# Mixture of experts: outputs stored slot by slot and gathered per token, instead of scattered with an add

## The chip, the cores and the metric

The program runs on one core of a Trainium2 chip. The metric is device time in microseconds (us) for one execution of the whole program, as the median of several runs. Five engines work side by side on their own instruction streams: TensorE (PE; its weight loads are PEld), VectorE (DVE), ScalarE (ACT), GpSimd (POOL) and SyncE (SP), which here only issues DMAs. Sixteen DMA engines move the data that SP's and POOL's queues ask for.

## The reference

Four sequences of 256 tokens, 256 wide (1024 tokens, float32), pass through four residual blocks, each behind a layer norm: gated linear attention, a mixture of experts, differential attention, and the same mixture of experts again. Only the mixture is touched by the change:

```python
logits = x2 @ gate_w.T                       # 1024 tokens, 64 experts
probs = softmax(logits)
top_w, top_i = top_k(probs, 8)
pos = place of the token among those of its expert
valid = pos < 128                            # each expert has 128 slots
xg = the tokens of each expert, by slot      # 64 x 128 x 256
h = silu(xg @ w_gate) * (xg @ w_up)          # 128 wide, per expert
y = (h @ w_down)                             # 64 x 128 x 256
out[token] = sum over its 8 experts of top_w * y[expert, pos]   # 0 where not valid
```

## The kernel before, in words

`hybrid_block` runs the four blocks in order; `mixture_of_experts` runs twice, as `moe1` and `moe2`. Between two blocks all engines meet at a barrier. Tokens lie as eight tiles of 128 in `g.x` (128 partitions, 8 tiles, 256 columns).

A mixture first normalises the tokens, stores them to a table in HBM (`xn_rows`), finds the eight best experts of each token, and numbers each expert's tokens (`pos`). Then it goes through the 64 experts one after the other, each engine with a software pipeline of its own; an expert takes these steps:

- DVE makes a one-hot table of the expert's slots (L1106), and TensorE turns it into the list of its tokens (L907); DVE's `finish` (L1123 to L1131) makes row numbers and weights from it for two experts at a time.
- POOL gathers the 128 tokens from `xn_rows` with one indirect DMA for each expert (`gather`, L835).
- TensorE transposes them (L917), DVE copies them (L1148), TensorE multiplies by the gate and up weights (L927, 4 instructions), ACT takes the silu (L1016), DVE multiplies (L1155), TensorE transposes (L936), ACT copies (L1022), TensorE multiplies by the down weights (L942).
- ACT scales each slot by its weight into one of four buffers `y` (`weigh`, L1030).
- POOL adds the 128 rows to their tokens' rows in HBM with one accumulating indirect DMA (`scatter`, L855). Even experts go to one accumulator in HBM, odd ones to another; a scatter waits for the one before it into the same accumulator (`added`).

POOL's order is written out by hand in `steps`: for each pair of experts, the two gathers of the pair six experts ahead, then the two scatters. `weigh` waits until the scatter of the expert four before has landed, since it reuses its buffer; DVE's `keep` (L1141, L1142) copies row numbers and weights for the scatter, behind the scatter of eight experts before.

The weights sit in a ring of 24 experts in SBUF. SP loads four more experts (nine DMAs, 1.5 MB, `load_experts`, L178 and L181) as soon as four have been used (L942 done), for experts 24 to 63; the first 24 were loaded during the block before.

One accumulator starts with the residual `x` (stored at L792), the other with zeros. Behind the last scatters SP loads both accumulators back in four parts (L817), DVE adds them into `g.x` (L1183), and `moe2` stores the parts to the output (L822); in `moe1` DVE takes the statistics for the next layer norm instead (L105).

## Time and profile before

| | us |
|---|---|
| timed runs, three | 982.28, 987.67, 989.73 |
| median | 987.67 |
| span of the profiled execution, first to last instruction | 982.1 |
| TensorE busy | 708.9 (72%) |
| VectorE busy | 596.9 (61%) |
| ScalarE busy | 405.2 (41%) |
| GpSimd busy | 411.4 (42%) |
| GpSimd in the 40 slices of the span, mixture stretches | 7 or 8 tenths |

The profiled execution has no time of its own beside its span; the lowest timed run is 0.2 us above that span. `moe1` runs through experts from about 211 to 422 us of the span, `moe2` from 745 to 960 us. Busy shares are averages over stages with different limits, so the mixture's stretches are read for themselves. Times in a timeline row are the start and the length, both in us from the start of the span; in a group of lines the mean is in ns.

### The profile page before, as it was taken

Reading aid. Unit: us, or ns where it says so; the run is one execution under the profiler, and the core shown is the slowest. Engines: PE = TensorE matmul, PEld = TensorE weight load, DVE = VectorE, ACT = ScalarE, POOL = GpSimd, SP = SyncE. Lnnn points to the kernel's source line nnn. Section 1 sums busy time; section 2 is a strip of 40 time slices with the busy share of each in tenths; the row PEclk is TensorE's granted clock in tenths of the full one; section 3 lists DMA queues with packets and bytes.
Section 4 is the critical chain, followed back from the end, with each engine's and each line's share of the span. In section 5 each row is a group of like instructions: output and inputs, shape, how many; then the busy total and the mean of one; then the engine's idle time right before and its main releaser. Section 6 shows DMA issues by size and latency. Waiting matters only on the chain. (4 is left out here: it accounts for less than half of the span.)

```text
span 982.1 us, 16111 instructions
## 1 busy us (share of the span) xinstructions
PE 708.9 (72%) x3980; PEld 511.2 (52%) x3982; DVE 596.9 (61%) x1749; ACT 405.2 (41%) x1190; POOL 411.4 (42%) x343
## 2 busy tenths in 40 slices
PE   4799996568677878706799896976558687777760
PEld 2356575456566766504544453543446566566650
DVE  3666665666455556325498889997666455455521
ACT  2544442513223223303379696997162222223230
POOL 1001101148778878732210202000105787777872
PEclk9999998569798889958879698999757989898995
DMA  9910000218788874558700000000113877887456
GB/s 303 319 66 1 0 1 1 89 43 175 176 193 193 182 178 80 75 117 224 206 0 1 1 1 0 0 1 1 46 43 68 195 175 191 182 197 143 75 75 155
DMA packets 128785, 102.53 MB, mean 104 GB/s; under 512 B 10577, under 2 KB 123985, under 8 KB 128738
## 3 DMA queue, kind: packets, MB, share of 16 engines
q1 hardware_dynamic: 104162, 68.41, 23.7%
q0 software_dynamic: 24576, 33.57, 20.6%
q8 instruction: 20, 0.33, 0.1%
q14 instruction: 27, 0.22, 0.1%
HBM read 77.04 MB, written 24.90 MB: 104 GB/s over the span
## 5 line engine op out<-in xcount | busy, mean ns | idle before, releaser
L855 POOL DMA_INDIRECT acc_rows<-moe_y,moe_add_row x128 | 206.6, 1614 | 61.9 <-issue 34.2
L835 POOL DMA_INDIRECT moe_xg<-xn_rows,moe_row x128 | 144.8, 1131 | 98.8 <-issue 85.9
L927 PE MATMUL moe_bank<-all_ring,moe_xgT 128*128 (+1 forms) x512 | 165.8, 453 | 0.2 <-DVE moe_xgT L1148 0.2
L1016 ACT ACTIVATE moe_act_g<-moe_bank 128x128 f32<-128x128 f32 x128 | 35.5, 277 | 276.1 <-PE moe_bank L927 276.0
L1148 DVE TENSOR_SCALAR moe_xgT<-moe_bank 128x256 f32<-128x256 f32 x128 | 54.1, 423 | 133.0 <-PE moe_bank L917 132.7
L917 PE MATMUL moe_bank<-all_cf,moe_xg 128*128 128x128 f32 x256 | 58.8, 316 | 96.7 <-DMA moe_xg<-xn_rows,moe_row 96.5
L1491 ACT ACTIVATE diff_prob<-diff_p_s,diff_neg_max 128x256 f32<-128x256 f32 x256 | 121.3, 539 | 1.3 <-DVE diff_neg_max L1590 1.3
L927 PEld LDWEIGHTS moe_bank<-all_ring,moe_xgT 128*128 128x128 f32 x512 | 104.7, 227 | 10.7 <-issue 0.3
L917 PEld LDWEIGHTS moe_bank<-all_cf,moe_xg 128*128 128x128 f32 x256 | 35.2, 162 | 120.3 <-DMA moe_xg<-xn_rows,moe_row 111.1
L907 PE MATMUL moe_bank<-moe_cols_now,moe_hot 128*128 128x5 bf16 x1024 | 78.4, 200 | 26.8 <-DVE moe_cols_now L1111 26.7
L907 PEld LDWEIGHTS moe_bank<-moe_cols_now,moe_hot 128*128 128x128 bf16 x1024 | 80.5, 162 | 30.4 <-DVE moe_pos L1099 14.9
L1106 DVE TENSOR_TENSOR moe_hot<-all_cb,moe_pos 128x1024 bf16<-128x1024 bf16 x128 | 87.6, 684 | 0.1
L942 PE MATMUL moe_bank<-all_ring,moe_hT 128*128 (+1 forms) x256 | 86.1, 422 | 1.7 <-ACT moe_hT L1022 1.7
L1402 PE MATMUL diff_p_o<-diff_mixT,diff_v_pad 128*32 128x256 f32 x256 | 75.4, 423 | 6.0 <-ACT diff_mixT L1500 5.7
L1590 DVE TENSOR_REDUCE diff_neg_max<-diff_p_s 128x4 f32<-128x1024 f32 x64 | 77.8, 1217 | 1.6 <-PE diff_p_s L1378 1.6
L1155 DVE TENSOR_TENSOR moe_h<-moe_act_g,moe_bank 128x128 f32<-128x128 f32 x128 | 36.8, 288 | 58.3 <-ACT moe_act_g L1016 58.2
L1491 ACT ACTIVATION_READ_ACCUMULATOR diff_prob<-diff_p_s,diff_neg_max 128x1 f32 x256 | 69.2, 274 | 0.0
L1611 DVE SCALAR_TENSOR_TENSOR diff_mix<-diff_prob,diff_ratio 128x256 f32<-128x256 f32 x128 | 67.5, 568 | 2.1
L1030 ACT ACTIVATE moe_y<-moe_bank,moe_weight 128x256 f32<-128x256 f32 x128 | 60.2, 471 | 11.1 <-DMA acc_rows<-moe_y,moe_add_row 10.9
L363 PE MATMUL gla_pa<-gla_xnT,gla_wqk_head 128*128 128x512 f32 x128 | 58.4, 599 | 6.8 <-DVE gla_ks L623 5.1
L942 PEld LDWEIGHTS moe_bank<-all_ring,moe_hT 128*128 128x128 f32 x256 | 54.2, 213 | 12.0 <-ACT moe_hT L1022 3.1
L1389 PE MATMUL diff_p_t<-all_cf,diff_mix 128*128 128x128 f32 x256 | 47.1, 312 | 14.3 <-DVE diff_mix L1611 14.2
(223 smaller groups left out, 1166.2 us busy)
## 6 DMA issues: line engine op xcount, KB each, us to landing
all_ring<-in_L_ffn_w_gate_dram SPq DMA_DIRECT2D x128, 128.0 KB
all_ring<-in_L_ffn_w_up_dram SPq DMA_DIRECT2D x128, 128.0 KB
all_ring<-in_L_ffn_w_down_dram SPq DMA_DIRECT2D x32, 512.0 KB
moe_acc_sum<-acc_rows SPq DMA_DIRECT2D x16, 256.0 KB, 5.0
acc_rows<-all_zero SPq DMA_DIRECT2D x2, 1152.0 KB, 7.3
acc_rows<-all_x SPq DMA_DIRECT2D x2, 1024.0 KB, 4.7
xn_rows<-moe_xn SPq DMA_DIRECT2D x2, 1024.0 KB, 5.2
moe_xg<-xn_rows,moe_row POOLq DMA_INDIRECT x128, 3.5
```

Of the source, the lines that this page charges most:

```text
L835: pool.indirect_dma_start(xg[k][:, :], None, table[:, :], bass.IndirectOffsetOnAxis(ap=row[k // FIN][:, k % FIN:k % FIN + 1], axis=0), bou ...
L855: pool.indirect_dma_start(accs[k % NACC][:, :], bass.IndirectOffsetOnAxis(ap=add_row[k // FIN][:, k % FIN:k % FIN + 1], axis=0), y[k % 4][ ...
L907: last = pe.matmul(p_tab[:, (k % FIN) * 8:(k % FIN) * 8 + 5], hot[k % 2][:, :, n], cols_now[k % 2][:, n, :], start=(n == 0), stop=(n == NT ...
L917: last = pe.transpose(p_x[k % 2][:, c * P:(c + 1) * P], xg[k][:, c * P:(c + 1) * P], ident)
L927: last = pe.matmul(p_gu[k % 2][:, 0:2 * F], xgT[k % 2][:, c, :], g.ring[:, ds(slot, 1), c * 2 * F:(c + 1) * 2 * F].rearrange("p e f -> p ( ...
L942: pe.matmul(p_y[k % 2][:, 0:D], hT[k % 2][:, :], g.ring[:, ds(slot, 1), KD * 2 * F:WEXP].rearrange("p e d -> p (e d)"), start=True, stop=T ...
L1030: act.activation(y[k % 4][:, :], p_y[k % 2][:, 0:D], ACT.Copy, scale=weight[k // FIN][:, k % FIN:k % FIN + 1]).then_inc(s.y_ready, 1)
L1106: dve.tensor_tensor(hot[k % 2][:, :, :], g.slot_number, pos[:, ds(e, 1), :].to_broadcast([P, CAP, NT]), ALU.is_equal)
L1402: last = pe.matmul(p_o[r:r + 32, half * SEQ:(half + 1) * SEQ], v_pad[:, c, h, :, :].rearrange("p a d -> p (a d)"), mixT[h % 2][:, c, :, :] ...
L1491: act.activation(prob[h % 2][:, t, i, :], p_s[h % 2][:, i, t, :], ACT.Exp, bias=neg_max[h % 2][:, 2 * i + t:2 * i + t + 1], accum_out=sums ...
L1590: dve.tensor_reduce(neg_max[h % 2][:, :], p_s[h % 2].rearrange("p a b s -> p (a b) s"), AX_X, ALU.max, negate=True).then_inc(s.max_ready, 1)
L1611: last = dve.scalar_tensor_tensor(mix[h % 2][:, t, :], prob[h % 2][:, t, 1, :], ratio[h % 2][:, t:t + 1], prob[h % 2][:, t, 0, :], ALU.mul ...
```

## The change

The scatter goes. `y` becomes four buffers of two experts each, and SP stores a pair as it lies to a table of slots in HBM (`slot_rows`: one row of zeros, then 64 x 128 slot rows) with one plain DMA of 256 KB (`store`). In the ring's part the stores stand around the loads of four experts; the rest stand behind the last load. `weigh` waits for the store of the pair four before. In the first mixture's and the second's loop POOL now only gathers tokens; behind the first eight experts DVE works out, once, in which slot rows each token's eight results lie (`found_row`). Behind the last expert POOL waits for all stores and gathers, for each of the eight tiles of tokens, eight rows per token with eight indirect DMAs (`look_up`), into one of two buffers `parts`; DVE sums the eight (a reduce) and adds the sum to `g.x`, and the tile's statistics or its store to the output follow.

Gone too are the store of `x` and most of the zeroing in HBM. A table of slot bases joins the constants. The diff, cut to its core:

```diff
-NACC = 2
+NYP = 4
-PARTS = 4
+SLOT_ROWS = NE * CAP + 1
...
-                for k, acc in enumerate(g.acc_rows):
-                    rows = (acc[TOK:ROWS, :] if k % NACC == 0 else acc).rearrange("(r p) d -> p r d", p=P)
-                    sp.dma_start(rows, g.zero[:, :].unsqueeze(1).to_broadcast([P, rows.shape[1], D])).then_inc(g.zeroed, 16)
+                for slots in g.slot_rows:
+                    sp.dma_start(slots[0:1, :], g.zero[0:1, :]).then_inc(g.zeroed, 16)
...
-        y = [m.sb(f"y{k}", [P, D]) for k in range(4)]
-        acc_sum = [m.sb(f"acc_sum{k}", [P, NT, D]) for k in range(NACC)]
+        y = [m.sb(f"y{k}", [P, FIN, D]) for k in range(NYP)]
+        based = m.sb("based", [P, NE, NT])
+        slot_of = m.sb("slot_of", [P, NT, NE])
+        found = m.sb("found", [P, NT, TOPK])
+        found_row = m.sb("found_row", [P, NT, TOPK], I32)
+        parts = [m.sb(f"parts{k}", [P, TOPK, D]) for k in range(2)]
+        y_sum = [m.sb(f"y_sum{k}", [P, D]) for k in range(2)]
...
+        slots_of = slot_rows[1:SLOT_ROWS, :].rearrange("(e p) d -> p e d", p=CAP)
...
-                sp.dma_start(accs[0][0:TOK, :].rearrange("(n p) d -> p n d", p=P), g.x[:, :, :]).then_inc(s.x_stored, 16)
...
+                def store(j):
+                    sp.wait_ge(s.y_ready, FIN * j + FIN)
+                    sp.dma_start(slots_of[:, FIN * j:FIN * j + FIN, :], y[j % NYP][:, :, :]).then_inc(y_stored[j % NYP], 16)
+
                 for q in range(ring, NE // LOAD):
+                    store(2 * (q - ring))
                     sp.wait_ge(s.y_proj, (q - ring + 1) * LOAD)
                     load_experts(sp, g, q * LOAD, q % ring * LOAD, g.ring_loaded[q % ring])
                     g.ring_uses[q % ring] += 1
+                    store(2 * (q - ring) + 1)
                     if q >= ring + 2:
                         landed(q - 2)
                 for q in range(NE // LOAD - 2, NE // LOAD):
                     landed(q)
-                for k in range(NACC):
-                    sp.wait_ge(added[k], 16 * (NE // NACC))
-                for part in range(PARTS):
-                    rows = slice(part * TOK // PARTS, (part + 1) * TOK // PARTS)
-                    for k in range(NACC):
-                        sp.dma_start(acc_sum[k][:, tiles(part), :],
-                                     accs[k][rows, :].rearrange("(n p) d -> p n d", p=P)).then_inc(acc_loaded[part], 16)
+                for j in range(2 * (NE // LOAD - ring), NE // FIN):
+                    store(j)
                 if out is not None:
-                    for part in range(PARTS):
+                    for n in range(NT):
...
-                def scatter(e, k):
...
+                def look_up(n):
+                    if n >= 2:
+                        pool.wait_ge(s.y_summed, n - 1)
+                    for k in range(TOPK):
+                        pool.indirect_dma_start(parts[n % 2][:, k, :], None, slot_rows[:, :],
+                                                bass.IndirectOffsetOnAxis(ap=found_row[:, n, k:k + 1], axis=0),
+                                                bounds_check=SLOT_ROWS - 1).then_inc(part_loaded[n % 2], 16)
+
+                for e in range(0, STEP, FIN):
+                    gathers(e, e)
+                with pool.Fori(1, NE // STEP) as it:
                     for k in range(0, STEP, FIN):
-                        if not (last and k + GATHER_LEAD >= STEP):
-                            gathers(e0 + k + GATHER_LEAD, (k + GATHER_LEAD) % STEP)
-                        for j in range(FIN):
-                            scatter(e0 + k + j, k + j)
...
+                        gathers(STEP * it + k, k)
+                pool.wait_ge(s.found_step, NT + 3)
+                for k in range(NYP):
+                    pool.wait_ge(y_stored[k], 16 * (NE // FIN // NYP))
+                for n in range(NT):
+                    look_up(n)
...
-                    if not (isinstance(e, int) and e < 4):
-                        act.wait_ge(added[k % NACC], 16 // NACC * (e - 4 - k % NACC) + 16)
-                    act.activation(y[k % 4][:, :], p_y[k % 2][:, 0:D], ACT.Copy,
+                    if k % FIN == 0 and not (isinstance(e, int) and e < FIN * NYP):
+                        act.wait_ge(y_stored[k // FIN], 16 // (FIN * NYP) * (e - k))
+                    act.activation(y[k // FIN][:, k % FIN, :], p_y[k % 2][:, 0:D], ACT.Copy,
...
                     if not (isinstance(e, int) and e < STEP):
-                        for j in range(FIN):
-                            dve.wait_ge(added[(k + j) % NACC], 16 // NACC * (e + j - STEP - (k + j) % NACC) + 16)
-                    dve.tensor_scalar(add_row[b][:, :], row[b][:, :], 1.0, None, ALU.mult).then_inc(s.add_row_ready, 1)
+                        dve.wait_ge(s.y_ready, e + FIN - STEP)
...
                 steps(0, first=True)
+                dve.tensor_tensor(based[:, :, :], pos[:, :, :], g.slot_base.unsqueeze(2).to_broadcast([P, NE, NT]),
+                                  ALU.add).then_inc(s.found_step, 1)
+                dve.wait_ge(s.found_step, 1)
+                dve.scalar_tensor_tensor(slot_of[:, :, :].rearrange("p n e -> p e n"), pos[:, :, :], float(CAP), based[:, :, :],
+                                         ALU.is_lt, ALU.mult).then_inc(s.found_step, 1)
+                dve.wait_ge(s.found_step, 2)
+                for n in range(NT):
+                    dve.max(found[:, n, :], slot_of[:, n, :]).then_inc(s.found_step, 1)
+                dve.wait_ge(s.found_step, NT + 2)
+                dve.tensor_scalar(found_row[:, :, :], found[:, :, :], 1.0, None, ALU.mult).then_inc(s.found_step, 1)
                 with dve.Fori(1, NE // STEP - 1) as it:
                     steps(STEP * it)
                 steps(NE - STEP, last=True)
-                for part in range(PARTS):
-                    dve.wait_ge(acc_loaded[part], 16 * NACC)
-                    dve.tensor_tensor(g.x[:, tiles(part), :], acc_sum[0][:, tiles(part), :], acc_sum[1][:, tiles(part), :],
-                                      ALU.add).then_inc(g.x_step, 1)
+                for n in range(NT):
+                    dve.wait_ge(part_loaded[n % 2], 16 * TOPK * (n // 2 + 1))
+                    dve.tensor_reduce(y_sum[n % 2][:, :], parts[n % 2][:, :, :].rearrange("p r d -> p d r"), AX_X,
+                                      ALU.add).then_inc(s.y_summed, 1)
+                    dve.wait_ge(s.y_summed, n + 1)
+                    dve.tensor_tensor(g.x[:, n, :], g.x[:, n, :], y_sum[n % 2][:, :], ALU.add).then_inc(g.x_step, 1)
```

On POOL, at the end of the loop over experts and behind it, the kernel before has (L835 gathers tokens, L855 scatters; the register rows work out what a wait compares with):

```order
L835 DMA moe_xg<-xn_rows,moe_row 128x256 x2
L850 REGISTER_ALU
L853 REGISTER_ALU
L855 DMA acc_rows<-moe_y,moe_add_row 1152x256 x2
L870 REGISTER_ALU
L870 COMPARE_AND_BRANCH
L835 DMA moe_xg<-xn_rows,moe_row 128x256 x2
L855 DMA acc_rows<-moe_y,moe_add_row 1152x256 x8
L787 UNCONDITIONAL_BRANCH
```

At the same place the changed kernel has (L853 is the gather of result rows in `look_up`):

```order
L841 REGISTER_ALU
L835 DMA moe_xg<-xn_rows,moe_row 128x256 x2
L859 REGISTER_ALU
L859 COMPARE_AND_BRANCH
L853 DMA moe_parts<-slot_rows,moe_found_row 128x256 x64
L788 UNCONDITIONAL_BRANCH
```

The scatters are gone from the loop, and 64 gathers of result rows stand in one row behind it.

On DVE, behind the eighth expert and ahead of the loop over the others, the kernel before has (L1106 and L1111 make the one-hot table, L1155 multiplies the next expert's gate and up halves, L1148 copies turned tokens):

```order
L1155 TENSOR_TENSOR moe_h<-moe_act_g,moe_bank 128x128
L1148 TENSOR_SCALAR moe_xgT<-moe_bank 128x256
L1106 TENSOR_TENSOR moe_hot<-all_cb,moe_pos 128x1024
L1111 TENSOR_SCALAR moe_cols_now<-moe_cols 128x40
L1178 UNCONDITIONAL_BRANCH
L1178 ISA
L1154 REGISTER_ALU
L1155 TENSOR_TENSOR moe_h<-moe_act_g,moe_bank 128x128
```

The changed kernel has there (the same work stands at L1147, L1140, L1100 and L1105):

```order
L1147 TENSOR_TENSOR moe_h<-moe_act_g,moe_bank 128x128
L1140 TENSOR_SCALAR moe_xgT<-moe_bank 128x256
L1100 TENSOR_TENSOR moe_hot<-all_cb,moe_pos 128x1024
L1105 TENSOR_SCALAR moe_cols_now<-moe_cols 128x40
L1170 TENSOR_TENSOR moe_based<-moe_pos,all_cf 128x512
L1173 SCALAR_TENSOR_TENSOR moe_slot_of<-moe_pos,moe_based 128x64x8
L1177 MAX moe_found<-moe_slot_of 128x8 x8
L1179 TENSOR_SCALAR moe_found_row<-moe_found 128x64
L1180 UNCONDITIONAL_BRANCH
L1180 ISA
L1146 REGISTER_ALU
L1147 TENSOR_TENSOR moe_h<-moe_act_g,moe_bank 128x128
```

Eleven instructions now stand between the table of expert 15 and the multiplication for expert 8.

## Rows read from the trace of the kernel before

**Rows 1.** The page's costliest groups, the two on POOL (busy us, mean ns | idle).

```profile
L855 POOL DMA_INDIRECT acc_rows<-moe_y,moe_add_row x128 | 206.6, 1614 | 61.9 <-issue 34.2
L835 POOL DMA_INDIRECT moe_xg<-xn_rows,moe_row x128 | 144.8, 1131 | 98.8 <-issue 85.9
```

**Rows 2.** The page's chain that ended last, shares of the span by line.

```profile
DMA moe_xg<-xn_rows,moe_row 5%; PE moe_bank L927 3%; DMA acc_rows<-moe_y,moe_add_row 2%; POOL acc_rows L855 2%; PE moe_bank L907 1%; PE moe_bank L942 1%; PE moe_bank L917 1%; POOL moe_xg L835 1%; DMA moe_acc_sum<-acc_rows 1%; ACT moe_y L1030 1%; PE moe_bank L888 1%; ACT moe_cols L994 0%; PE moe_bank L936 0%; SPq L817 0%; DVE moe_ln_var L116 0%
```

**Rows 3.** Timeline of POOL in the second mixture (start, length, idle before).

```profile
741.99 1.01 POOL L835 DMA_INDIRECT moe_xg<-xn_rows,moe_row  x1 [0.38 <-issue]
743.30 1.01 POOL L835 DMA_INDIRECT moe_xg<-xn_rows,moe_row  x1 [0.30 <-issue]
...
757.88 1.11 POOL L835 DMA_INDIRECT moe_xg<-xn_rows,moe_row  x1 [0.30 <-DMA acc_rows<-moe_y,moe_add_row]
...
760.66 1.62 POOL L855 DMA_INDIRECT acc_rows<-moe_y,moe_add_row  x1 [0.30 <-issue]
...
764.76 1.09 POOL L835 DMA_INDIRECT moe_xg<-xn_rows,moe_row  x1 [0.30 <-issue]
```

**Rows 4.** Timeline of TensorE in the second mixture, early experts.

```profile
752.80 1.11 PE L927 MATMUL moe_bank<-all_ring,moe_xgT 128*128 128x256 f32 x4
...
754.96 1.11 PE L927 MATMUL moe_bank<-all_ring,moe_xgT 128*128 128x256 f32 x4
...
770.02 0.44 PE L917 MATMUL moe_bank<-all_cf,moe_xg 128*128 128x128 f32 x2 [2.96 <-DMA moe_xg<-xn_rows,moe_row]
```

**Rows 5.** Windows: stretch, length, busy PE, PEld, DVE, ACT, POOL; PEclk, DMA share, GB/s.

```profile
10.00:30.00 20.00, 17.66 (x43) 7.96 (x44) 10.47 (x21) 7.48 (x15) 0.61 (x1) 1.00 1.12 322
712.60:718.60 6.00, 6.00 (x30) 6.00 (x30) 2.38 (x16) 3.02 (x5) 0.00 (x0) 0.50 0.51 175
738.00:752.00 14.00, 10.39 (x63) 8.27 (x64) 8.15 (x33) 0.98 (x4) 7.04 (x7) 0.53 0.27 77
752.00:761.00 9.00, 8.96 (x70) 7.87 (x68) 7.43 (x33) 3.85 (x14) 5.70 (x5) 1.00 0.39 61
767.00:782.00 15.00, 10.79 (x69) 8.75 (x68) 7.79 (x33) 4.40 (x14) 11.47 (x9) 0.89 0.84 195
...
915.00:930.00 15.00, 10.06 (x79) 8.72 (x80) 7.46 (x35) 3.75 (x12) 12.25 (x10) 1.00 0.48 83
```

**Rows 6.** Timeline of the end of the second mixture, all engines.

```profile
950.59 1.03 PE L927 MATMUL moe_bank<-all_ring,moe_xgT 128*128 128x256 f32 x4
...
952.00 1.03 PE L927 MATMUL moe_bank<-all_ring,moe_xgT 128*128 128x256 f32 x4
...
955.32 0.70 PE L942 MATMUL moe_bank<-all_ring,moe_hT 128*128 128x256 f32 x2 [0.57 <-ACT moe_hT L1022]
...
959.50 0.47 ACT L1030 ACTIVATE moe_y<-moe_bank,moe_weight 128x256 f32<-128x256 f32 x1 [1.40 <-DMA acc_rows<-moe_y,moe_add_row]
...
978.09 0.69 DVE L1183 TENSOR_TENSOR all_x<-moe_acc_sum 128x512 f32<-128x512 f32 x1 [0.63 <-DMA moe_acc_sum<-acc_rows]
```

**Rows 7.** Timeline of the first mixture: fourth expert, last result, last statistics.

```profile
217.99 1.11 PE L927 MATMUL moe_bank<-all_ring,moe_xgT 128*128 128x256 f32 x4
...
421.67 0.47 ACT L1030 ACTIVATE moe_y<-moe_bank,moe_weight 128x256 f32<-128x256 f32 x1 [1.51 <-DMA acc_rows<-moe_y,moe_add_row]
...
441.37 0.75 DVE L105 BATCH_NORM_STATS2 all_stats<-all_x 128x6 f32<-128x256 f32 x2
```

**Rows 8.** Landings: the gathers of tokens (L835, whole span), and the output's stores.

```profile
DMA to landing us min/median/max: 2.8/3.5/6.4
...
out_dram<-all_x SPq DMA_DIRECT2D x4, 256.0 KB, 2.9
```

**Rows 9.** Groups of DVE instructions (busy us, mean ns | idle), nearest to the added ones.

```profile
L1590 DVE TENSOR_REDUCE diff_neg_max<-diff_p_s 128x4 f32<-128x1024 f32 x64 | 77.8, 1217 | 1.6 <-PE diff_p_s L1378 1.6
L1099 DVE TENSOR_TENSOR moe_pos<-moe_off,moe_bank 128x512 bf16<-128x512 f32 x2 | 4.9, 2427 | 0.0
L1057 DVE MAX8 moe_top<-moe_logits 128x8 f32<-128x64 f32 x16 | 2.8, 218 | 7.4 <-ACT moe_logits L982 7.4
```

More of the change, by code:

```diff
@@ L722, in gated_linear_attention, with mixture_of_experts @@
         m.free_sems()
-def mixture_of_experts(nc, g, tag, table, accs, out=None):
+def mixture_of_experts(nc, g, tag, table, slot_rows, out=None):
     with ExitStack() as stack:
@@ L754, in mixture_of_experts @@
         weight_new = [m.sb(f"weight_new{k}", [P, FIN]) for k in range(STEP // FIN)]
-        add_row = [m.sb(f"add_row{k}", [P, FIN], I32) for k in range(STEP // FIN)]
         weight2 = [m.sb(f"weight2{k}", [P, FIN]) for k in range(2)]
@@ L778, in mixture_of_experts @@
         s.cols_ready, s.silu_ready, s.weight_ready, s.top_step = m.new_sems("cols_ready", "silu_ready", "weight_ready", "top_step")
-        s.off_ready, s.route_step, s.add_row_ready, s.fin_step = m.new_sems("off_ready", "route_step", "add_row_ready", "fin_step")
+        s.off_ready, s.route_step, s.y_summed, s.fin_step = m.new_sems("off_ready", "route_step", "y_summed", "fin_step")
         gathered = [m.sem(f"gathered{k}") for k in range(STEP)]
-        added = [m.sem(f"added{k}") for k in range(NACC)]
-        acc_loaded = [m.sem(f"acc_loaded{k}") for k in range(PARTS)]
-        def tiles(part):
-            return slice(part * NT // PARTS, (part + 1) * NT // PARTS)
+        y_stored = [m.sem(f"y_stored{k}") for k in range(NYP)]
+        part_loaded = [m.sem(f"part_loaded{k}") for k in range(2)]
+        slots_of = slot_rows[1:SLOT_ROWS, :].rearrange("(e p) d -> p e d", p=CAP)
         with nc.Block() as block:
@@ L847, in gathers @@
                         gather(e + j, k + j)
-                def scatter(e, k):
-                    pool.wait_ge(s.y_ready, e + 1)
-                    pool.sem_inc(s.pool_gate, 1)
-                    if not (isinstance(e, int) and e < NACC):
-                        pool.wait_ge(added[k % NACC], 16 // NACC * (e - k % NACC))
-                        pool.sem_inc(s.pool_gate, 1)
-                    pool.indirect_dma_start(accs[k % NACC][:, :],
-                                            bass.IndirectOffsetOnAxis(ap=add_row[k // FIN][:, k % FIN:k % FIN + 1], axis=0),
-                                            y[k % 4][:, :], None, bounds_check=ROWS - 1,
-                                            compute_op=ALU.add).then_inc(added[k % NACC], 16)
-                def steps(e0, last=False):
-                    for k in range(0, STEP, FIN):
-                        if not (last and k + GATHER_LEAD >= STEP):
-                            gathers(e0 + k + GATHER_LEAD, (k + GATHER_LEAD) % STEP)
-                        for j in range(FIN):
-                            scatter(e0 + k + j, k + j)
-                for e in range(0, GATHER_LEAD, FIN):
-                    gathers(e, e)
-                steps(0)
-                with pool.Fori(1, NE // STEP - 1) as it:
-                    steps(STEP * it)
-                steps(NE - STEP, last=True)
+                def look_up(n):
[8 more added lines that the diff above has]
+                with pool.Fori(1, NE // STEP) as it:
+                    for k in range(0, STEP, FIN):
+                        gathers(STEP * it + k, k)
[4 more added lines that the diff above has]
+                    look_up(n)
             @block.tensor
@@ L1691 @@
 CF_EMPTY, CF_ONE = 2 * P, 2 * P + 1
-CF_COS = 2 * P + 2
+CF_BASE = 2 * P + 2
+CF_COS = CF_BASE + NE
 CF_SIN = CF_COS + 4 * HD
@@ L1707, in constants @@
     cf[:, CF_ONE] = 1.0
+    cf[:, CF_BASE:CF_BASE + NE] = np.arange(NE) * CAP + 1
     angle = np.float32(1.0) / np.power(np.float32(1250), np.linspace(0.0, 1.0, HD // 2, dtype=np.float32))
```

26 lines of the change are left out of this document (13 added, 13 removed).

## The prediction

> **What bounds the kernel now.** I began with the page's groups and its chain of waits. The two costliest groups of the whole program stand on POOL: 128 scatters of 1614 ns and 128 gathers of 1131 ns [rows 1]. In the chain the longest share is not an engine at all but the landing of the gathered tokens, 5%, and scatters and their landings add 4% [rows 2]. So the mixtures are late because tokens come late. The POOL timeline shows why: a gather takes 1.01 to 1.11 us, a scatter 1.62, with 0.30 us between two instructions even where nothing is waited for; from one pair of gathers to the next (757.88 to 764.76) pass 6.88 us, 3.44 per expert [rows 3]. POOL is an engine that issues without a pause, and its list sets the pace of the loop.
>
> The TensorE timeline shows the pace that the others could keep. While gathered tokens were still in stock, one expert followed the other in 2.16 us (752.80 to 754.96), and later TensorE idles 2.96 us before a transpose because a gather had not landed [rows 4]. The windows say the same by stage: in 752 to 761 TensorE is busy 8.96 of 9.00 us at a granted clock of 1.00 (2.4 GHz); in 767 to 782 it is busy 10.79 of 15 us and the mean granted clock is 0.89, with 1.2 GHz for a part of it; DVE is busy 7.43 of 9 us at the full pace, which leaves it a margin [rows 5]. Beyond POOL, TensorE at 2.17 us per expert is next.
>
> **What the change takes away.** Without scatters POOL needs for an expert one gather, 1.01 + 0.30 = 1.31 us, and is ahead of everyone. I expect TensorE's pace, so long as the DMA engines follow. Their demand, per expert: weights 393 KB at the 322 GB/s of the pure loading stretch, 1.22 us (1.37 if I count its share of 1.12); a gather 0.27 x 14 / 8 = 0.47 us, from the stretch with eight gathers and no loads; a store 0.51 x 6 / 8 = 0.38 us, from the stretch in which 1 MB of tokens is stored [rows 5]. That is 2.1 to 2.2 us, as much as TensorE needs, for the 40 experts during which the ring is filled, and 0.9 behind them. Two resources at the same pace do not hide each other fully, so I take 2.25 us for these 40 and 2.17 after them. The bounds: 2.17 if all is hidden; 2.81 if a plain store held the DMA engines as long as a scatter does (0.48 x 15 / 5 experts - 0.47 = 0.97 us from 915 to 930, where no weights move [rows 5]). The value is near the low end because a plain store of the same bytes has a row and costs 0.38.
>
> From the gate and up product of expert 3 to that of expert 63 are 60 steps: 40 x 2.25 + 14 x 2.17 + 6 x 1.65 = 130.3 us. The last six have no table to make; the last of them takes 1.41 before [rows 6], and 1.65 is an estimate between that and 2.17. From the last such product to the last scaled result the rows of before give 952.00 to 956.02 for TensorE and 0.47 for ACT, 4.5 us [rows 6].
>
> DVE's new eleven instructions stand in the way of expert 8's multiplication. One sum over 512 columns (0.69, as L1183 [rows 6]), one product written with turned dimensions (0.69 to 2.43, L1099 does the like), eight maxima of 0.218 (1.74) and a copy of 0.2 make 3.3 to 5.1 us [rows 9]. TensorE has about one expert's work ready behind it, so 1 us is left at least; a stop of some 3 us can be followed by a fall of the clock, as after 770.02 [rows 4, 5]. I take 5 us per mixture, with 1 to 7 as bounds.
>
> So the last result stands at 752.80 + 130.3 + 5 + 4.5 = 892.6 in the second mixture, where before it ended at 959.97 [rows 4, 6]: 67.4 us gained. In the first: 217.99 + 139.8 = 357.8 against 422.14 [rows 7], 64.3 gained. Together 131.7 us.
>
> **What it adds behind the last expert.** This is the other half, and here nothing lies beside POOL. In the second mixture: the last store is issued 0.1 us behind the result and lands in 2.9, as the output's 256 KB do [rows 8]; POOL starts 0.3 later; 64 gathers follow each other in 63 steps of 1.31 us, 82.5 [rows 3]; the last lands in 2.8, the shortest landing, since the load is light [rows 8]; DVE sums 2048 elements, 2.4 us at 1217 ns for 1024 [rows 9]; it adds 256 columns, 0.4; from there to the end 982.1 - 978.78 = 3.3 as before [rows 6]. Sum 94.7 us; before it was 982.1 - 959.97 = 22.1, so 72.6 more. In the first mixture the statistics (0.4 for one tile) stand in place of the output: 91.8 against 442.12 - 422.14 = 20.0 [rows 7], 71.8 more. Together 144.4 us. DVE's sum of one tile lies beside the next tile's eight gathers (10.5 us), and so does the wait for a free `parts` buffer: landing 2.8 and sum 2.4 are over well within them. If gathers were free, these would cost 3 us a tile.
>
> How long a gather takes there is the largest term: 1.31 is the step of undisturbed gathers; the loop's mean of 1131 ns [rows 1] gives 1.43, 7.6 us more per mixture. I take the low end, since 1.01 stands in the rows with no scatter around, and DVE was at work there too. The Trainium skill, "SBUF — State Buffer", section "Who interferes with whom", says that on trn2 a reduce of DVE never holds the port pair that GpSimd needs, while copies and tensor_scalar can; the only long DVE work beside the gathers of result rows is a reduce. By that rule the step is 1.31 and the sum stays; by the loop's mean, where such copies run, it would be 15 us higher.
>
> **What costs nothing.** The store of x and the zeroing go from SP's queue at times when POOL waits for DVE's first row numbers anyway. ACT's wait for a store is for the pair four before: eight experts, 17 us, against four experts' weights that may stand ahead of it in the queue (4 x 1.22 = 4.9 us) and its landing of 2.9; if that cover went, ACT, and then TensorE through `y_ready`, would wait for the rest. Behind SP's wait in `store` the next weight loads are queued; they have 24 experts of stock. DVE's `keep` waits for a result of six experts before and makes one copy less.
>
> **The sum.** 144.4 - 131.7 = 12.7 us more. The profiled span of 982.1 becomes 994.8; it lies 0.2 us below the lowest timed run and 5.6 below the median, so I add the difference to the median: 987.67 + 12.7 = 1000.4 us. About 1% (978 to 997) is what a measurement of this kernel can tell from no change.
>
> **Rivals.** (A) The loop hides everything: 2.17 us in all of the 40 steps (3.2 us less) and 1 us instead of 5 for the insertion, 7.2 less per mixture, 986.0: no change. For it speaks that weights have 24 experts of stock; against it that gathers would have to land in time while the DMA engines are full. (B) The gathers of result rows take the loop's mean, 1.43: 987.67 + 12.7 + 15.1 = 1015.5. (C) The DMA engines bound the loop because plain stores are as dear as scatters: (2.81 - 2.25) x 40 = 22.4 more per mixture, 1045.2. Landings of up to 6.4 us while weights move [rows 8] speak for it, the 0.38 us of the token store against. (D) Faster: in a straight run of 64 gathers without a wait POOL has the next ready, and the 0.30 us between two vanish. Then 63 x 0.30 = 18.9 less per mixture, 962.6. The change turns to a gain when the step is below 1.31 - 12.7 / 126 = 1.21 us. Against it: the same 0.30 stands between two gathers of one pair, where nothing is waited for either.
>
> **How the numbers follow.** Forecast 0.37 (its own range 996 to 1010), A 0.32, B 0.15, C 0.10, D 0.06. Slower by over 1%: forecast, B and C, 0.62; within 1%: A, 0.32; faster: D, 0.06. The range takes in A and B and the near part of C: 984 to 1036.
>
> **What would show it.** Steps right: TensorE's products of successive experts 2.2 us apart with the granted clock near 1.00; no wait of TensorE for gathers beyond a few; last results near 358 and, counted from the start of the second mixture's experts, 147 us behind its first product; a stretch of about 85 us in each mixture in which only POOL and its DMAs work. Wrong: steps of 2.5 us or more while weights move (C), a gap on DVE and TensorE behind expert 7 of much more than 5 us, a step between result gathers off 1.31 (B or D), or ACT waiting for `y_stored`.

## The result, and the profile after

The changed kernel takes 1002.42 us (median of 4 runs, 1001.27 to 1005.07), the kernel before in the same comparison 988.7 us: a ratio of 1.0149, 95% interval 1.0108 to 1.0189. The change makes the kernel slower by 1.5%. The profiled execution has a span of 1000.2 us, 18.1 more than before, and a mean granted clock of 0.818 where before had 0.849. The profiled execution of before was the fastest of its four (982.28 us, 6.4 below their median), that of the changed kernel stood near its median, so the spans differ by more than the medians do (18.1 against 13.7).

By stage, in us of the two profiled executions (first product: the first gate and up product of a mixture; last result: the end of the last scaled result):

| stage | before | after | difference | predicted |
|---|---|---|---|---|
| start to first product, mixture 1 | 210.93 | 209.24 | -1.7 | 0 |
| experts, mixture 1 (first product to last result) | 211.2 | 146.4 | -64.8 | -64.3 |
| tail, mixture 1 (last result to last statistics) | 20.0 | 95.1 | +75.1 | +71.8 |
| last statistics to first product, mixture 2 | 303.0 | 303.1 | +0.1 | 0 |
| experts, mixture 2 | 214.8 | 148.75 | -66.1 | -67.4 |
| tail, mixture 2 (to the end) | 22.1 | 97.55 | +75.4 | +72.6 |
| sum | 982.1 | 1000.2 | +18.1 | +12.7 |

So 131 us are gained beside the experts and 150 are paid behind them. The groups on POOL and the sum on DVE, from the page, answer to [rows 1] and [rows 9]; the landings to [rows 8]:

```profile
L835 POOL DMA_INDIRECT moe_xg<-xn_rows,moe_row x128 | 136.0, 1062 | 213.2 <-PE moe_bank L911 120.9
L853 POOL DMA_INDIRECT moe_parts<-slot_rows,moe_found_row x128 | 131.5, 1028 | 63.5 <-issue 34.8
...
L1185 DVE TENSOR_REDUCE moe_y_sum<-moe_parts 128x256 f32<-128x2048 f32 x16 | 57.5, 3592 | 126.6 <-DMA moe_parts<-slot_rows,moe_found_row 126.6
...
slot_rows<-moe_y SPq DMA_DIRECT2D x64, 256.0 KB, 4.9
...
moe_xg<-xn_rows,moe_row POOLq DMA_INDIRECT x128, 4.2
moe_parts<-slot_rows,moe_found_row POOLq DMA_INDIRECT x128, 2.8
```

POOL's scatters of 206.6 us are gone and 131.5 us of look-ups stand in their place; POOL does less, but at a place where TensorE and ACT have nothing to do and DVE only sums what POOL fetches. The windows of a loaded stretch of the experts and of the tail (columns as in [rows 5]) show it:

```profile
790.00:811.00 21.00, 19.69 (x155) 17.60 (x153) 15.84 (x70) 8.38 (x27) 8.59 (x9) 1.00 0.92 275
905.00:990.00 85.00, 0.00 (x0) 0.00 (x0) 28.11 (x14) 0.00 (x0) 65.20 (x64) 0.50 0.37 107
```

In the first TensorE is busy 19.69 of 21 us at a granted clock of 1.00, with the DMA engines 0.92 busy. In the second TensorE and ACT do nothing for 85 us; POOL issues 64 gathers, DVE is busy for 28.11 us, the DMA engines 0.37. The granted clock there is 0.50 (1.2 GHz) after TensorE has stopped, which is why the mean clock of the whole execution is lower than before: it is an effect of the tail, not a cause.

The end of the second mixture, from the timeline of all engines, answers to [rows 6]:

```profile
988.13 1.01 POOL L853 DMA_INDIRECT moe_parts<-slot_rows,moe_found_row  x1 [0.31 <-issue]
989.45 1.01 POOL L853 DMA_INDIRECT moe_parts<-slot_rows,moe_found_row  x1 [0.30 <-issue]
993.27 3.59 DVE L1185 TENSOR_REDUCE moe_y_sum<-moe_parts 128x256 f32<-128x2048 f32 x1 [7.32 <-DMA moe_parts<-slot_rows,moe_found_row]
996.90 0.42 DVE L1188 TENSOR_TENSOR all_x<-all_x,moe_y_sum 128x256 f32<-128x256 f32 x1
```

The first look-up starts at 905.58, 2.93 us behind the last result at 902.65; the last at 989.45, 83.87 us later, 1.331 us a step; its rows are there at 993.27, 3.82 us after its start.

In the experts' part products follow each other in 2.17 us, but about every eighth takes 3.4 to 4.0 us. The chain that ended last, in order of time (start, length, what), says why:

```profile
773.22 0.60 DVE moe_based L1170
773.85 1.09 DVE moe_slot_of L1173
774.96 1.12 DVE moe_found L1177 x8
...
780.93 6.76 DMA moe_xg<-xn_rows,moe_row
...
802.05 6.71 DMA moe_xg<-xn_rows,moe_row
...
820.94 6.43 DMA moe_xg<-xn_rows,moe_row
```

First the new computation of the slot rows, then gathers of tokens; the chain has five of them, which land after 6.0 to 7.0 us. One of them in TensorE's timeline:

```profile
805.84 1.11 PE L921 MATMUL moe_bank<-all_ring,moe_xgT 128*128 x4
...
807.22 0.27 PE L930 MATMUL moe_bank<-all_cf,moe_h 128*128 128x128 f32 x1
808.80 0.44 PE L911 MATMUL moe_bank<-all_cf,moe_xg 128*128 128x128 f32 x2 [1.31 <-DMA moe_xg<-xn_rows,moe_row]
...
809.53 1.11 PE L921 MATMUL moe_bank<-all_ring,moe_xgT 128*128 x4
```

The gather issued at 802.05 is needed at 807.5 and comes at 808.80; the step from product to product (805.84 to 809.53) is 3.69 instead of 2.17. What sets its start is no longer POOL's list, but DVE's row numbers for it (L1125):

```profile
800.88 0.16 DVE L1125 SCALAR_TENSOR_TENSOR moe_row<-moe_number,moe_empty 128x2 int32<-128x2 f32 x1
802.05 1.09 POOL L835 DMA_INDIRECT moe_xg<-xn_rows,moe_row  x1 [1.93 <-PE moe_bank L911]
```

They are written at 801.04, and the gather starts 1.0 us later, behind 1.93 us in which POOL was idle. The row names a transpose (L911) as what ended the idle time, but the one that this gather has to wait for, of expert 17, had ended at 792.51. From the ninth expert of this mixture on every pair of gathers starts 0.9 to 1.0 us behind its row numbers. So the row numbers leave this gather 5.4 us; what an earlier table of row numbers would do was not tried.

### The profile page after: what moved, and what is told of

Read it like the earlier page. It is cut to its first block and busy times, and to the rows that moved or that the text cites. A ratio compares the mean times of both kernels' runs of the same rounds, so it can differ in the third digit from the quotient of the medians.

```text
span 1000.2 us, 15705 instructions
## 1 busy us (share of the span) xinstructions
PE 668.2 (67%) x3980; PEld 489.5 (49%) x3982; DVE 650.2 (65%) x1731; ACT 403.9 (40%) x1190; POOL 327.6 (33%) x343
## 5 line engine op out<-in xcount | busy, mean ns | idle before, releaser
L835 POOL DMA_INDIRECT moe_xg<-xn_rows,moe_row x128 | 136.0, 1062 | 213.2 <-PE moe_bank L911 120.9
L853 POOL DMA_INDIRECT moe_parts<-slot_rows,moe_found_row x128 | 131.5, 1028 | 63.5 <-issue 34.8
L921 PE MATMUL moe_bank<-all_ring,moe_xgT 128*128 (+1 forms) x512 | 146.6, 410 | 0.0
L1185 DVE TENSOR_REDUCE moe_y_sum<-moe_parts 128x256 f32<-128x2048 f32 x16 | 57.5, 3592 | 126.6 <-DMA moe_parts<-slot_rows,moe_found_row 126.6
L921 PEld LDWEIGHTS moe_bank<-all_ring,moe_xgT 128*128 128x128 f32 x512 | 94.3, 205 | 7.5
L1100 DVE TENSOR_TENSOR moe_hot<-all_cb,moe_pos 128x1024 bf16<-128x1024 bf16 x128 | 87.5, 684 | 0.1
L936 PE MATMUL moe_bank<-all_ring,moe_hT 128*128 (+1 forms) x256 | 77.3, 384 | 1.5 <-ACT moe_hT L1016 1.5
L149 PE MATMUL diff_p_s<-all_cf,diff_xn 128*128 128x128 f32 x16 | 3.7, 424 | 100.1 <-DVE diff_xn L119 100.1
L1140 DVE TENSOR_SCALAR moe_xgT<-moe_bank 128x256 f32<-128x256 f32 x128 | 54.3, 424 | 24.3 <-PE moe_bank L911 24.1
L1147 DVE TENSOR_TENSOR moe_h<-moe_act_g,moe_bank 128x128 f32<-128x128 f32 x128 | 36.8, 288 | 49.6 <-ACT moe_act_g L1010 49.3
L911 PE MATMUL moe_bank<-all_cf,moe_xg 128*128 128x128 f32 x256 | 52.0, 286 | 9.5 <-DMA moe_xg<-xn_rows,moe_row 9.5
```

Source lines behind the costliest of these rows:

```text
L835: pool.indirect_dma_start(xg[k][:, :], None, table[:, :], bass.IndirectOffsetOnAxis(ap=row[k // FIN][:, k % FIN:k % FIN + 1], axis=0), bou ...
L853: pool.indirect_dma_start(parts[n % 2][:, k, :], None, slot_rows[:, :], bass.IndirectOffsetOnAxis(ap=found_row[:, n, k:k + 1], axis=0), bo ...
L911: last = pe.transpose(p_x[k % 2][:, c * P:(c + 1) * P], xg[k][:, c * P:(c + 1) * P], ident)
L921: last = pe.matmul(p_gu[k % 2][:, 0:2 * F], xgT[k % 2][:, c, :], g.ring[:, ds(slot, 1), c * 2 * F:(c + 1) * 2 * F].rearrange("p e f -> p ( ...
L936: pe.matmul(p_y[k % 2][:, 0:D], hT[k % 2][:, :], g.ring[:, ds(slot, 1), KD * 2 * F:WEXP].rearrange("p e d -> p (e d)"), start=True, stop=T ...
L1100: dve.tensor_tensor(hot[k % 2][:, :, :], g.slot_number, pos[:, ds(e, 1), :].to_broadcast([P, CAP, NT]), ALU.is_equal)
```

## The experiments

The theory: (1) the tail is the number of look-ups times POOL's time to issue one, and nothing else; (2) the experts' part is at TensorE's pace but for gathers of tokens that land late because weight loads stand in their way; (3) the computation of the slot rows costs one long step; (4) what POOL had to do for an accumulating scatter set the pace before. Rivals: landings, bytes or DVE's sums set the tail; the turn of POOL's loop makes gathers late; and, for the whole, that the DMA engines were the bound. Ratios are to the kernel before in the same comparison; times of stages come from the profiled executions.

**Half of the look-ups.**

```diff
-                    for k in range(TOPK):
+                    for k in range(TOPK // 2):
```

> Leaves out four of each token's eight rows: 32 look-up gathers behind the last expert of a mixture instead of 64, and a sum over four rows. My account (GpSimd issues the look-ups one by one, 1.01 us and 0.32 us between them, and nothing else sets the tail): 32 x 1.33 = 42.6 us less per mixture and half of the reduce, 1.8 us, together 2 x 44.4 = 88.8 us: about 914 us; the experts' part stays at 146 to 149 us a mixture. Rival (landings, or VectorE's sums, set the tail): the step between look-ups grows above 1.4 us or the tail falls by less than 35 us a mixture, so above 930 us.

Measured: 917.0 us, ratio 0.924 (0.916 to 0.932). The 32 look-ups of the second mixture start from 861.96 to 902.75, 1.316 us a step, and its tail is 53.6 us long, 43.9 less. The row of look-ups itself is 43.1 us shorter (40.8 instead of 83.9), by their count, as (1) says; the reduce gives 1.7 and the last landing 1.0, and the output's last store ends 1.9 later behind the last addition.

**Rows of half the length.**

```diff
-  parts[n % 2][:, k, :], None, slot_rows[:, :],
+  parts[n % 2][:, k, :], None, slot_rows[:, :].rearrange("r (a d) -> (r a) d", a=2),
```

> Looks up the same 64 times per mixture, but each row has half its length (512 bytes; half of the sum is left out, and the rows taken are not the right ones). My account (the tail is the count of gathers times GpSimd's time to issue one): the step stays at 1.32 to 1.33 us, only the reduce halves (-1.8 us per mixture, and up to 1 us from a shorter last landing): 997 to 999 us. Rival (the bytes moved set the step): it falls towards half, down to 40 us less per mixture: 920 to 960 us.

Measured: 998.4 us, ratio 1.004 (1.0003 to 1.0077). The page's group for the look-ups:

```profile
L853 POOL DMA_INDIRECT moe_parts<-slot_rows,moe_found_row x128 | 129.2, 1010 | 63.4 <-issue 38.4
```

Half the bytes, the same 1010 ns, and a step of 1.315 us. The bytes have no part in the step, and the rival falls.

**Small weight loads.**

```diff
-                    load_experts(sp, g, q * LOAD, q % ring * LOAD, g.ring_loaded[q % ring])
+                    load_experts(sp, g, q * LOAD, q % ring * LOAD, g.ring_loaded[q % ring], 16)
```

(the new argument is the number of partitions loaded).

> Of the weights of experts 24 to 63 only 16 of 128 partitions are loaded (the rest keep the weights of an earlier expert), so the DMA engines carry an eighth of that traffic; all waits stay. My account (the long step of each eighth expert is TensorE waiting for a gather of tokens that lands late, 6.4 to 7.0 us, behind weight loads): the five waits of 1.0 to 1.6 us in each mixture vanish and all steps are 2.17 us: 6 to 7 us less per mixture, about 989 us. Rival (the long step comes from the turn of GpSimd's loop, which issues that gather late): the waits stay, within 2 us of 1002.

Measured: 991.0 us, ratio 0.9998 (0.996 to 1.003). The experts' parts shrink to 140.3 and 140.5 us. From the fourth product to the 58th every step is 2.16 to 2.18 us, but for the one with the slot rows in it (3.95 and 3.94). The landings of the gathers of tokens (L835, whole span, min, median and max), of this kernel:

```profile
DMA to landing us min/median/max: 2.7/2.9/4.0
```

and of the changed kernel:

```profile
DMA to landing us min/median/max: 2.7/4.2/7.1
```

POOL's loop turns as before, so the rival falls: the waits come from weight loads. That they fall so often on every eighth expert, while loads come with every fourth, is not explained by this; in other runs they also stand elsewhere (steps of 2.3 to 3.1 in between).

**Rows added as they land.**

```diff
-  dve.tensor_reduce(y_sum[n % 2][:, :], parts[n % 2][:, :, :].rearrange("p r d -> p d r"), AX_X, ALU.add)
-  dve.tensor_tensor(g.x[:, n, :], g.x[:, n, :], y_sum[n % 2][:, :], ALU.add)
+  for k in range(TOPK):
+      dve.wait_ge(part_loaded[n % 2][k], 16 * (n // 2 + 1))
+      dve.tensor_tensor(g.x[:, n, :], g.x[:, n, :], parts[n % 2][:, k, :], ALU.add)
```

> Each row is added to x as it lands (64 additions of 128x256 per mixture) in place of one strided sum over eight rows per tile; nothing is left out. My account (behind the last landing stand one reduce of 3.59 us and one addition of 0.42 us): one addition of about 0.4 us is left, 3.5 us less per mixture, about 995 us, if the gathers keep their 1.01 us beside the additions. Rival (additions that read two arrays hinder GpSimd's issue, where the reduce does not): the gathers beside them take 1.1 us or more, +6 us or more per mixture, about 1008 us.

Measured: 998.2 us, ratio 1.008 (1.004 to 1.012), 0.7% less than the change's own ratio, as expected. The end of the second mixture now:

```profile
987.51 1.01 POOL L853 DMA_INDIRECT moe_parts<-slot_rows,moe_found_row  x1 [0.30 <-issue]
...
991.02 0.43 DVE L1188 TENSOR_TENSOR all_x<-all_x,moe_parts 128x256 f32<-128x256 f32 x1 [0.88 <-DMA moe_parts<-slot_rows,moe_found_row]
```

One addition of 0.43 us stands behind the last landing, and the tail is 93.8 us instead of 97.55. The gathers keep their 1.01 us.

**Slot rows computed behind the last expert.** The block of L1170 to L1179 is moved behind the last `steps`.

> The slot rows are computed by VectorE behind the last expert instead of behind the eighth; nothing is left out. My account: the 3.2 us of VectorE's work (0.68 + 1.08 + 1.11 + 0.20 and their gaps) no longer stands between two experts, whose step was 3.92 us there instead of 2.17; behind the last expert it lies beside the 2.9 us in which the last store lands, after VectorE's last product of the experts. So 1.8 to 3.2 us less per mixture: 996 to 999 us. By the price of the prediction (5 us per mixture): 992 us. Rival (the long step at that place comes from a late gather too, or the computation ends after the last store and delays the first look-up): no change, 1001 to 1004 us.

Measured: 1006.1 us, ratio 1.016 (1.007 to 1.025). This interval is 18 us wide, so the time cannot tell the 4 to 6 us in question; the trace can, and it bears out the rival. The first look-up is not delayed (2.93 us behind the last result, as before the move). The long step only moved on by one expert:

```profile
780.25 0.27 PE L930 MATMUL moe_bank<-all_cf,moe_h 128*128 128x128 f32 x1
782.57 0.44 PE L911 MATMUL moe_bank<-all_cf,moe_xg 128*128 128x128 f32 x2 [2.04 <-DMA moe_xg<-xn_rows,moe_row]
```

Where VectorE's stretch had stood, TensorE now waits 2.04 us for a late gather (a step of 4.43 us; 3.98 in the first mixture). So, as the kernel stands, taking the stretch of 3.2 us out of the loop gives nothing back, because a late gather takes its place.

**Weights in groups of two experts.**

```diff
-LOAD = 4
+LOAD = 2
```

(with SP's stores and waits for landings kept at the same experts.)

> Weights are loaded in groups of two experts instead of four, twice as often, each group half as large; nothing is left out. If a gather of tokens is late because it queues behind a whole group's bytes (four experts, 1.5 MB, 5.6 us at 280 GB/s), half the group makes it late by half or less: the waits of 1.0 to 1.6 us shrink to under 0.5 us and 4 to 7 us go per mixture, 989 to 995 us. Rival (what counts is the mean load of the DMA engines, 0.90 to 0.94 busy, whatever the pieces): the gathers' landing stays at 6 to 7 us at its longest and the time within 3 us of 1002.

Measured: 993.9 us, ratio 1.002 (0.9986 to 1.0055). The experts' parts are 140.3 and 140.3 us, as short as with an eighth of the bytes, and behind the step with the slot rows none exceeds 2.23 until the table work ends; the landings:

```profile
DMA to landing us min/median/max: 2.7/4.1/5.3
```

The median stays (4.2 before the edit), the longest falls from 7.1 to 5.3, below the 5.4 us that TensorE gives a gather (802.05 to 807.5 above). The mean load of the DMA engines did not fall meanwhile. The same stretch as above, now without a wait:

```profile
790.00:811.00 21.00, 21.00 (x163) 18.97 (x163) 16.75 (x73) 8.88 (x29) 10.58 (x10) 1.00 0.98 299
```

TensorE is busy all the time at a DMA share of 0.98, where it waited at 0.92. So not the mean load makes TensorE wait, but the size of the pieces in front of a gather.

**Two of eight rows looked up early.** POOL looks up the row of a token's first expert beside the last token gathers, that of the second right behind them.

```diff
+                    if e >= 50:
+                        look_up_early((e - 50) // FIN, 0, 40)
...
+                for n in range(NT):
+                    look_up_early(n, 1, 48)
```

> For each token the row of its first expert is looked up beside the last two turns of the token gathers, and that of its second expert in GpSimd's idle time right behind them, both into a buffer of their own; the six others behind the last expert as before. This holds only for routings where these experts come before the 40th and the 48th, as in this input; nothing is left out. My account (the tail is a row of gathers on GpSimd, and GpSimd is idle for half of the experts' part and for 12.5 us before its end): 16 x 1.32 = 21 us less per mixture and 0.9 us of the reduce, about 958 us; the experts' part grows by no more than 2 us a mixture. Rival (early look-ups delay the gathers of tokens on GpSimd or on the DMA engines, and TensorE waits for them): the experts' part grows by over 5 us a mixture, above 968 us.

Measured: 961.9 us, ratio 0.968 (0.960 to 0.976). The experts' parts are 147.2 and 146.8 us, as in the changed kernel; the second tail is 75.6 us, 22.0 less. POOL's timeline around the end of the experts:

```profile
875.10 1.01 POOL L863 DMA_INDIRECT moe_early<-slot_rows,moe_found_row  x1 [0.30 <-issue]
876.42 1.01 POOL L838 DMA_INDIRECT moe_xg<-xn_rows,moe_row  x1 [0.31 <-issue]
...
890.97 1.01 POOL L863 DMA_INDIRECT moe_early<-slot_rows,moe_found_row  x1 [0.30 <-DMA slot_rows<-moe_y]
892.29 1.01 POOL L856 DMA_INDIRECT moe_parts<-slot_rows,moe_found_row  x1 [0.31 <-issue]
```

POOL goes from the early look-ups into the others without a pause; in the changed kernel it stood idle for 12.5 us before the first. The early rows reach a little into the tail: its first look-up starts 4.16 us behind the last result (888.13) instead of 2.93. The kernel is good only for routings like this input's, as the expectation says.

**A scatter that does not add, in the kernel before.**

```diff
-                                            y[k % 4][:, :], None, bounds_check=ROWS - 1,
-                                            compute_op=ALU.add).then_inc(added[k % NACC], 16)
+                                            y[k % 4][:, :], None, bounds_check=ROWS - 1).then_inc(added[k % NACC], 16)
```

> The kernel before, with each expert's rows written by an indirect DMA that does not add: the sums over experts are left out. If GpSimd's issue sets the 1.62 us of an accumulating scatter through its 128 row numbers, as it sets the 1.01 us of a gather, the plain one takes 1.0 to 1.1 us of GpSimd, and the step of the experts falls from 3.3 us by 0.55 to 2.75 us: 60 x 0.55 = 33 us less per mixture, about 922 us. If the adding is done by the DMA engines and paid there (the accumulate waits for landing), GpSimd's time stays at 1.62 us and the time within 10 us of 988; then the chance of the dear DMA engines in the prediction rested on the wrong resource.

Measured: 914.4 us, ratio 0.922 (0.912 to 0.932). The two groups on POOL, beside [rows 1]:

```profile
L835 POOL DMA_INDIRECT moe_xg<-xn_rows,moe_row x128 | 138.8, 1085 | 98.7 <-issue 85.3
L855 POOL DMA_INDIRECT acc_rows<-moe_y,moe_add_row x128 | 135.7, 1060 | 67.4 <-issue 28.8
```

The scatter falls from 1614 to 1060 ns and the mean step of the experts in the first mixture to (388.19 - 212.53) / 63 = 2.79 us, near POOL's 1.085 + 1.060 + 2 x 0.30 = 2.75. So POOL's time set the pace of the kernel before, but for the gathers that come late by themselves (last run), and 0.55 us of each scatter was the price of adding.

**Three edits together**: groups of two, rows added as they land, slot rows behind the last expert.

> Three of the edits together, for any routing, nothing left out: weights in groups of two experts, rows added as they land, slot rows computed behind the last expert. My account: the gains add up, -12.9 (groups) and -7 (adds) and, now that no late gather takes the place of VectorE's stretch of 3.2 us, -1.75 per mixture: 1002.4 - 23.4 = 979 us, that is 0.99 of the kernel before. Rival (the additions beside the row of gathers or the groups take from each other, or another wait stands where the stretch stood, as behind the last expert it only moved): 983 to 990 us, no difference from before that can be told.

Measured: 981.9 us, ratio 0.990 (0.987 to 0.994): the ratio of the account, at a time between it and the rival's. The experts' parts are 138.2 and 140.0 us. With small groups the move of the slot rows is worth 2.1 us in the first mixture, where all steps from the fourth on are 2.18 or less; in the second one gather is late again at that place:

```profile
768.31 0.44 PE L910 MATMUL moe_bank<-all_cf,moe_xg 128*128 128x128 f32 x2 [1.00 <-DMA moe_xg<-xn_rows,moe_row]
```

**Small groups, rows added as they land, two early rows.**

> Groups of two experts, rows added as they land, and two of a token's eight rows looked up beside and right behind the last token gathers, as in the run with two early rows (so for this input's routing only; nothing is left out; the slot rows are computed behind the eighth expert again). If the price of the tail is GpSimd's row of gathers behind the last store and nothing else, the gains add up: 1002.4 - 12.9 - 7 - 40 = 942 us. Rival (with the experts' steps at 2.17 us throughout, GpSimd has less idle time in front of the last store, and the second early row reaches into the tail): 945 to 955 us.

Measured: 948.0 us, ratio 0.956 (0.951 to 0.961). This is the fastest kernel of the study, but good for this input's routing only. The time is that of the rival. The first of the late look-ups starts 4.49 us behind the last result (355.36 against 350.87, and 873.95 against 869.46) instead of 2.93: the early rows reach into each tail by 1.6 us. That is 3.1 of the 6 us that the sum of the gains is short of. The two steps behind that of the slot rows account for another 2.9: they are 3.11 and 2.69 us in the first mixture, 2.87 and 2.93 in the second, where they were 2.17 with small groups alone. The window over them in the second mixture:

```profile
752.00:758.00 6.00, 6.00 (x39) 5.16 (x39) 4.33 (x21) 1.84 (x6) 2.33 (x3) 0.72 0.86 264
```

TensorE does not wait there, but its mean granted clock is 0.72. Why the clock fell at this place in this run and not with small groups alone is open.

**Small groups in the kernel before.**

```diff
-LOAD = 4
+LOAD = 2
```

> The kernel before with weights loaded in groups of two experts; nothing is left out. If the step of 3.3 us in its loop is GpSimd's time for a gather and an accumulating scatter, and late gathers only take slack that GpSimd's row has anyway, nothing is gained: within 4 us of 988. Rival (late gathers stop the loop of before as well): 5 to 13 us less, and then the comparison of the two kernels with small groups is again 1.0149.

Measured: 972.3 us, ratio 0.981 (0.977 to 0.986). The rival was right: late gathers stop the loop of before too. From first to last product the mixtures take 200.6 and 201.3 us instead of 203.6 and 206.9, and the longest landing of a gather is 4.7 us instead of 6.4 [rows 8]. Up to the last result the experts' parts are 4.9 and 7.7 us shorter, which covers the 12.1 us between the two profiled executions; the medians differ by 19.4, and the rest is not accounted for. In the second half of the loop pairs of experts still take 4.4 + 2.17 = 6.6 us, which is POOL's row (2 x (1.62 + 1.10 + 0.60) = 6.6). This is the fastest of these kernels that holds for any routing. With small groups in both, the changed kernel is slower: 1.002 / 0.9813 = 1.021. Even with the three edits together it stays at 0.990 / 0.9813 = 1.009 of this kernel, so their gain over before is one that before could have had too.

## Why the prediction came out, point by point

**The mechanism and the sign: right.** The loop gains 131, the tail costs 150, and both halves are where the prediction put them. Half the look-ups take 43.9 of the tail's 97.55 us; 16 early look-ups take 22.0, close to their number times 1.32; half the bytes leave the step as it is. That the median lies only 2.0 us from the forecast is in part luck: between the profiled executions the change costs 18.1 us where 12.7 were forecast, and the tails below are what was short.

**The experts' part: its sum was right, its terms were not.** Predicted were 139.8 us from the product of expert 3 to the last result; measured were 139.3 in the first mixture and 141.1 in the second. The term "40 experts at 2.25" stood for 3.2 us lost to full DMA engines. There is no such slow pace: steps are 2.17 at a DMA share of 0.92, and with small groups at 0.98; in between gathers land late: added up, what the steps take above 2.17 for that reason is 4.9 us in the first mixture and 8.3 in the second (1.5 of these in two steps behind such a wait, 2.71 and 3.08 us, at a mean granted clock of 0.71 from 846.50 to 852.30). The term for the insertion was 5 us. Its step was 1.75 us longer in the second mixture; in the first it was 1.8 us longer, and the two behind it another 1.4, because the granted clock fell:

```profile
220.00:229.00 9.00, 9.00 (x74) 8.19 (x73) 7.88 (x32) 3.68 (x13) 4.41 (x5) 1.00 0.73 189
233.40:239.00 5.60, 5.60 (x34) 4.77 (x34) 3.90 (x18) 1.57 (x6) 2.10 (x2) 0.70 0.82 232
```

TensorE had waited 0.68 and 0.67 us in the long step from 229.40 to 233.35; behind it the mean granted clock was 0.70, part of the time at 1.2 GHz. So the insertion cost 1.75 and 3.2 us where 5 were booked, and moving it away gained nothing. So 8.2 us were booked for the two terms together, and 8.1 and 10.1 came: too little for one and too much for the other cancelled, by luck, wholly in the first mixture and for the most part in the second. Rival C, DMA engines as the bound, did not come: the price is not a slower step, but a wait now and then that goes when the loads come in smaller pieces.

**The tail: 2.9 us too short in the second mixture (94.7 against 97.55), 3.3 in the first (91.8 against 95.1).** In the second, term by term, predicted and measured: store to first look-up 3.3 and 2.93; 63 steps 82.5 and 83.87; last landing 2.8 and 3.82; sum 2.4 and 3.63 with its gap; addition 0.4 and 0.42; to the end 3.3 and 2.88. The mis-sized terms are the 63 steps (1.4 us, next point), the sum (1.2) and the last landing (1.0); two others were booked 0.8 too high. The sum was taken from a reduce that looks for a maximum over 256 neighbouring elements in PSUM (1217 ns for 1024, [rows 9]), where this one adds eight elements that lie 256 apart in SBUF (3592 ns for 2048, 1.75 ns an element instead of 1.19; 1885 ns for 1024 in the run with half of the look-ups); which of these differences makes it dearer no run tried. Why the last three gathers of a mixture land after 3.2 to 3.8 us, where the median is 2.8, is open; with half of the look-ups the last took 2.8, with 48 of them 3.0 to 3.1.

**The step of the look-ups, rivals B and D.** Predicted 1.31, measured 1.331, and 1.315 wherever nothing disturbed it. The 0.30 us between two gathers stays in a run of 64 (against D), and the loop's mean of 1.43 does not apply (against B). The rule drawn on for this, the Trainium skill's "SBUF — State Buffer", "Who interferes with whom", held: the 29 look-ups that began beside a reduce took 1.01 to 1.02 us. What lengthens 13 of the 128 look-ups is in the last section.

**Rival A, a loop that hides everything:** it takes smaller groups of weights to come about. Then the kernel is at 1.002 of before: within 1%, but for another reason than A had, since the insertion stays (3.94 us for its step).

**What the prediction did not see:** it put TensorE's waits for gathers [rows 4] down to POOL's list alone. A part of them came from weight loads in pieces of four experts, in both kernels; with pieces of two before gains 1.9% and the changed kernel 1.3%.

## What to carry to other kernels

Moving work off the engine that paces a loop pays only if it comes to stand beside something; here POOL's indirect DMAs fell by 84 us (206.6 + 144.8 - 136.0 - 131.5) and the time rose, because the rest stands alone behind the last expert. Two of the eight rows looked up beside the experts made it a gain of 3.2%, if for this routing only. Before paying such a tail, look at what the loop's bound was made of: here 0.55 us of each scatter was the adding, and 3.0 and 5.6 us of the two mixtures were gathers behind loads that were cut too coarse. A step that looks expensive in the trace (the slot rows' 1.75 us) may hide another wait: move it alone before it is booked as a gain.

## What the runs showed of the hardware that was not expected

An indirect DMA that adds costs POOL more than one that does not: 1614 and 1060 ns for the same 128 rows of 1 KB. Rows of half the length cost POOL the same 1010 ns.

Of the 128 look-ups 13 take 1.05 to 1.26 us, and all 13 begin inside an addition of DVE whose two inputs both lie in SBUF. Two of them, from the timeline of the changed kernel:

```profile
931.89 0.42 DVE L1188 TENSOR_TENSOR all_x<-all_x,moe_y_sum 128x256 f32<-128x256 f32 x1
932.06 1.14 POOL L853 DMA_INDIRECT moe_parts<-slot_rows,moe_found_row  x1 [0.31 <-DVE moe_y_sum L1185]
...
942.62 0.42 DVE L1188 TENSOR_TENSOR all_x<-all_x,moe_y_sum 128x256 f32<-128x256 f32 x1
942.73 1.20 POOL L853 DMA_INDIRECT moe_parts<-slot_rows,moe_found_row  x1 [0.30 <-DVE moe_y_sum L1185]
```

